# AdaLN block on one core: other places for the low halves, the loads and the end of the attention; modulation by channel

## The edit

The change does the following.

1. Loads and stores. The load of the output weights goes from behind the first modulation products to behind the second low half of the r, k, v weights, into another buffer. In a feed-forward stage the load of the next stage's rows (`xh`) goes behind the first load of W1 and W3 blocks. The output's second tile is stored as soon as its last quarter is added, and its first tile in two halves.
2. Modulation. The four shift and scale vectors are made by channel, with the weights as the stationary operand and silu(c) (4 columns) as the moving one, where before they were made as rows of 512, copied by ScalarE and transposed. The two gates are still made as rows.
3. The start of VectorE. The layer norm statistics of tile 0 go ahead of the decay factors; the maxima of the second and third weights go behind the maxima of the modulation.
4. The output weights' scale and halves. The scale stays in tile 0 but one chunk later, the high and low halves go to tile 1.
5. Low halves of the normalised tiles. In the batches with "w13", `split_n` goes from the start of a tile to behind the tile's second scan.
6. The end of the attention. The batch sums of the last batch go into the output product; the low halves of the first tile of the last pass go between the reads of that product, and the transforms of the next part's first rows go behind the normalisation; the feed-forward part waits for all but the last four reads.
7. In the feed-forward part GpSimd's `combine_h` goes from step 6 to step 5.

```diff
-            sp.wait_ge(mod_ready, 2)
-            sp.dma_start(watt_stage[3], w_att_v[3]).then_inc(watt_in[3], 16)
             sp.dma_start(had, hadamard).then_inc(had_in, 16)
...
                 sp.dma_start(wmod_rest[:, :, 2 * D * i:2 * D * (i + 1)], w_mod_v[:, :, 2 * D * (i + 1):2 * D * (i + 2)]
                              ).then_inc(wmod_in[i + 1], 16)
+            sp.wait_ge(wsplit, 2)
+            sp.dma_start(watt_stage[3], w_att_v[3]).then_inc(watt_in[3], 16)
...
-                if st < NS - 1:
-                    sp.wait_ge(t2_ready, 2 * KC * (st + 1))
-                    for i in range(2):
-                        sp.dma_start(xh[i].rearrange("p a b -> p (a b)"), x1_dram[2 * st + 2 + i]
-                                     ).then_inc(xh_in[i], 16)
                 for half in range(2):
                     hb = 2 * st + half
                     for m in range(HALF):
                         if HALF * hb + m + 3 < NS * HC:
                             load_w13(HALF * hb + m + 3)
+                        if half == 0 and m == 0 and st < NS - 1:
+                            sp.wait_ge(t2_ready, 2 * KC * (st + 1))
+                            for i in range(2):
+                                sp.dma_start(xh[i].rearrange("p a b -> p (a b)"), x1_dram[2 * st + 2 + i]
+                                             ).then_inc(xh_in[i], 16)
...
-                sp.wait_ge(y_done, 16 * (st + 1))
-                for i in range(2):
-                    sp.dma_start(out_tiles[2 * st + i], x1[i]).then_inc(y_out[i], 16)
+                sp.wait_ge(y_done, 16 * (st + 1) - 2)
+                sp.dma_start(out_tiles[2 * st + 1], x1[1]).then_inc(y_out[1], 16)
+                for tp in range(2):
+                    sp.wait_ge(y_done, 16 * (st + 1) - 1 + tp)
+                    sp.dma_start(out_tiles[2 * st][:, 2 * tp:2 * tp + 2], x1[0][:, 2 * tp:2 * tp + 2]
+                                 ).then_inc(y_out[0], 16)
...
-                        if half == 1 and more and it == 6:
+                        if half == 1 and more and it == 5:
                             combine_h(st + 1, 0)
...
-            copy_mod_rows((SA, CA))
...
-                        if c == 1 and prep == "max" and t == 0:
+                        if c == 1 and prep == "max" and t == 1:
                             weight_high(3)
...
-                    if last and t == TPB - 1:
-                        act.wait_ge(state_done, KC * NT)
-                        act.wait_ge(out_done, KC * NT)
-                        for j in range(KC):
-                            modulate2(0, 0, j, bank_gap[j])
...
+            dve.wait_ge(xa_in, 16)
+            ln_statistics(xa, ln_stat, ln_var, 0)
             for c in range(KC):
                 done(nc.vector.tensor_tensor(col(d_tile, c), decay_pow[:, c, T - 1:T], col(dec, c), ALU.mult))
...
-            for i in range(3):
-                weight_peak(col(block_peaks, i), i)
+            weight_peak(col(block_peaks, 0), 0)
             for i in range(2):
                 mod_peak(col(peaks, 1 + i), i)
+            for i in (1, 2):
+                weight_peak(col(block_peaks, i), i)
...
-                    if qkv and wo and t > 0:
+                    if prep == "w2" and t > 0:
                         split_n(n, t)
...
+                            if prep == "w13" and t > 0 and c == 1:
+                                split_n(n, t)
...
                                 if prep == "max" and t == 0:
-                                    output_scale()
+                                    output_peak()
...
+                            if prep == "max" and t == 1 and c == 2:
+                                weight_low(3)
                             if prep == "max" and t == 0 and c == 2:
-                                weight_low(3)
+                                output_scale()
...
-                        split_n(n + 1, 0)
...
+                            if last and t == TPB - 1 and c > 0:
+                                split_n(n + 1, 0, (c - 1,))
+                        if last and t == TPB - 1:
+                            split_n(n + 1, 0, (KC - 1,))
...
-                    pe.wait_ge(mod_copied, v + 1)
+                    pe.wait_ge(wmod_in[v // 2], 16)
+                    weight, first = (wmod_first, SA) if v < GA else (wmod_rest, GA)
                     for c in range(KC):
-                        last = nc.tensor.transpose(ps[bank_mod_t(i)][:, NB * c:NB * (c + 1)],
-                                                   mod_rows[0:NB, v * D + P * c:v * D + P * (c + 1)], ident[0:NB, 0:NB])
+                        at = D * (v - first) + P * c
+                        for k in range(KC):
+                            last = nc.tensor.matmul(ps[bank_mod_t(i)][:, NB * c:NB * (c + 1)], weight[:, k, at:at + P],
+                                                    silu_c[:, NB * k:NB * (k + 1)], start=(k == 0), stop=(k == KC - 1))
                     last.then_inc(modt_ready, 1)
...
-            mod_rows_of((SA, CA), wmod_first, [wmod_in[0], wmod_in[0]])
+            mod_channels((0, 1))
...
-                            mod_rows_of((GA, SB, CB, GB), wmod_rest, [wmod_in[1], wmod_in[1], wmod_in[2], wmod_in[2]])
+                            mod_channels((2, 3))
+                            mod_rows_of((GA, GB))
...
+                            if final and t == TPB - 1 and k == 1:
+
+                                pe.wait_ge(r_read, KC * NT)
+                                sum_means(b, 4)
+                            if final and t == TPB - 1 and k == 2:
+                                sum_spreads(b, 4)
...
-            pe.wait_ge(wo_read, TC * (NT + TPB))
+            pe.wait_ge(wo_read, TC * (NT + TPB - 1))
```

More of the change, by code:

```diff
@@ L109, in adaln_block_kernel @@
         xh = [place(49 + 8 * i, [P, TC, D]) for i in range(2)]
-        xp = [xa, place(24, [P, TC, D])]
+        xp = [(xa[:, 0:2], xa[:, 2:4]), (place(79, [P, 2, D]), place(174, [P, 2, D]))]
         h_sum = place(65, [P, 7, T])
@@ L127, in adaln_block_kernel @@
         watt_stage = [xr[0], xr[1], stage_a.rearrange("p (a b) -> p a b", a=KC),
-                      place(126, [P, KC, D])]
+                      xr[1]]
         ident = place(206, [P, P])
@@ L177, in bank_mod_t @@
         def bank_mod_t(i):
-            return 6 + i if i < 2 else i - 2
+            return 6 + i if i < 2 else i - 1
         def bank_wo(c, t, qkv):
@@ L187, in parts, with chunk @@
             return tile.rearrange("p (i l) t -> p l i t", l=2)
+        def chunk(tile, i):
+            return tile[i // 2][:, i % 2, :] if isinstance(tile, tuple) else tile[:, i, :]
         def ln2_source(st, kk, j):
@@ L427, in phase1 @@
                         else:
-                            sp.wait_ge(r_ready, KC * (NT - 1))
+                            sp.wait_ge(h1_done, KC * NT)
                         i = t - (TPB - 2)
-                        sp.dma_start(xp[i].rearrange("p a b -> p (a b)"), x1_dram[i]).then_inc(xh_in[i], 16)
+                        for h in range(2):
+                            sp.dma_start(xp[i][h].rearrange("p a b -> p (a b)"), x1_dram[i][:, 2 * D * h:2 * D * (h + 1)]
+                                         ).then_inc(xh_in[i], 16)
                     if prep == "max":
@@ L437, in phase1 @@
                         if t >= 2:
-                            sp.wait_ge(mod_ready, 6)
+                            sp.wait_ge(mod_ready, 2)
+                            if t == TPB - 1:
+                                sp.wait_ge(wsplit, 4)
                             sp.dma_start(xr[t - 2], x_tiles[t - 2]).then_inc(xr_in[t - 2], 16)
@@ L505, in _ @@
                 if st > 0:
-                    sp.wait_ge(y_out[0], 16 * st)
+                    sp.wait_ge(y_out[0], 32 * st)
                     sp.wait_ge(y_out[1], 16 * st)
@@ L533, in _ @@
                         load_w2(r)
-                sp.wait_ge(y_done, 16 * (st + 1))
-                for i in range(2):
-                    sp.dma_start(out_tiles[2 * st + i], x1[i]).then_inc(y_out[i], 16)
-            for i in range(2):
-                sp.wait_ge(y_out[i], 16 * NS)
+                sp.wait_ge(y_done, 16 * (st + 1) - 2)
[4 more added lines that the diff above has]
+                                 ).then_inc(y_out[0], 16)
+            sp.wait_ge(y_out[0], 32 * NS)
+            sp.wait_ge(y_out[1], 16 * NS)
         @block.gpsimd
@@ L798, in copy_mod_rows @@
             def copy_mod_rows(vectors):
-                for v in vectors:
-                    act.wait_ge(mod_ready, v + 1)
+                for i, v in enumerate(vectors):
+                    act.wait_ge(mod_ready, i + 1)
                     copy(mod_rows[0:NB, v * D:(v + 1) * D], ps[bank_mod(v)][0:NB, :]).then_inc(mod_copied, 1)
-            copy_mod_rows((SA, CA))
             def weight_high(i):
@@ L852, in high_t, with normalise_batch @@
                 copy(halves[:, 0, 3:7], stage_t.rearrange("p (i q w) -> p i q w", i=4, w=64)).then_inc(prep2_hi, 1)
```

(87 more changed lines are left out.)

## What the kernel has to compute

```python
mod = (silu(c) @ wmod).reshape(4, 6, 1, 512)        # c: 4 x 512, wmod: 512 x 3072
sa, ca, ga, sb, cb, gb = six modulation vectors     # ga, gb: pushed away from zero (0.25)
h = layernorm(x) * (1 + ca) + sa                    # x: 4 x 2048 x 512
r, k, v = sigmoid(h @ Wr.T), h @ Wk.T, h @ Wv.T
d = sigmoid(decay); scale = d ** position
state = cumsum(k * v / clip(scale, 1e-10)) * scale  # along the sequence
out = r * state
normed = (out - mean) * rsqrt(var + eps) * gn_weight + gn_bias   # mean, var over a whole batch
x = x + ga * (normed @ Wo.T)
h = layernorm(x) * (1 + cb) + sb
hidden = fwht(silu(h @ W1.T) * (h @ W3.T))          # 2048 wide
x = x + gb * (hidden @ W2.T)
```

## Baseline

| | |
|---|---|
| time, median of 3 runs | 2651.29 us (2648.02 to 2652.03) |
| the profiled execution: its own time, its span | 2650.61 us, 2648.8 us |
| TensorE busy (matmul) | 2542.9 us, 96% of the span |
| VectorE busy | 1798.3 us, 68% |
| ScalarE busy | 1119.3 us, 42% |
| GpSimd busy | 1012.9 us, 38% |
| TensorE in the slice from 60 to 80 us | busy 14.47 of 20 us |
| TensorE in the slices 250 to 400 and 400 to 550 us | busy 136.15 and 137.08 of 150 us |
| TensorE in the slices 760 to 780 and 800 to 850 us | busy 12.89 of 20, 42.86 of 50 us |

### One profiled run, no edit

How to read it: one execution, slowest core, us unless ns; L and a number is a source line. 1 busy time by engine, 2 the same in 40 slices (tenths; PEclk the granted TensorE clock), 3 DMA queues, 4 the chain that set the end, 5 groups by cost and what they waited for, 6 DMA issues and landing times.

```text
span 2648.8 us, 37384 instructions
## 1 busy us (share of the span) xinstructions
PE 2542.9 (96%) x14480; PEld 1429.9 (54%) x14480; DVE 1798.3 (68%) x2216; ACT 1119.3 (42%) x1618; POOL 1012.9 (38%) x708
## 2 busy tenths in 40 slices
PE   6998998999988999999999999999999999999998
PEld 2344444444433566475665746556475664746656
DVE  7788787787755767566576666757566675766655
ACT  3234435436445535435343443533444353354432
POOL 0114464464446325233423523433343252334223
PEclk8999999999999999999999999999999999999999
DMA  7232334234545423432532343353243235224321
GB/s 269 101 143 88 112 109 166 92 127 151 183 141 231 163 98 110 181 100 105 192 116 88 123 170 102 101 192 110 91 166 125 98 110 189 98 98 162 116 89 62
DMA packets 102549, 348.68 MB, mean 132 GB/s; under 512 B 7140, under 2 KB 22884, under 8 KB 94568
## 3 DMA queue, kind: packets, MB, share of 16 engines
q1 hardware_dynamic: 102376, 346.29, 37.1%
HBM read 286.47 MB, written 59.79 MB: 131 GB/s over the span
## 4 chain that ended last, share of the span: by engine, by line
PE 69%; POOL 4%; DMA 3%; issue 2%; DVE 1%; ACT 1%; POOLq 0%; DVEq 0%; ACTq 0%
PE bank L1728 13%; PE bank L1732 12%; PE bank L1730 12%; PE bank L1804 7%; PE bank L1802 7%; PE bank L1805 7%; DMA arena<-w_scratch 3%; PE bank L1530 2%; PE bank L1528 2%; PE bank L1529 2%; PE bank L1536 1%; POOL arena L688 1%; PE bank L1691 1%; PE bank L1690 1%; PE bank L1689 1%
## 5 line engine op out<-in xcount | busy, mean ns | idle before, releaser
L1728 PE MATMUL bank<-arena 128*128 128x512 f16 x1792 | 680.7, 380 | 23.3 <-DMA arena<-w_scratch 12.3
L1730 PE MATMUL bank<-arena 128*128 128x512 f16 x1792 | 680.6, 380 | 0.0
L1732 PE MATMUL bank<-arena 128*128 128x512 f16 x1792 | 680.4, 380 | 0.0
L751 ACT ACTIVATE arena<-bank 128x512 f32<-128x512 f32 (+1 forms) x502 | 297.4, 597 | 893.8 <-PE bank L1732 719.5
L1802 PE MATMUL bank<-arena 128*128 128x256 f16 x1792 | 488.5, 273 | 0.0
L1805 PE MATMUL bank<-arena 128*128 128x256 f16 x1792 | 488.5, 273 | 0.0
L1804 PE MATMUL bank<-arena 128*128 128x256 f16 x1792 | 488.4, 273 | 0.0
L751 ACT ACTIVATE arena<-arena 128x512 f16<-128x512 f32 (+4 forms) x392 | 356.5, 950 | 151.3 <-POOL arena L722 59.2
L717 POOL TENSOR_TENSOR arena<-arena 128x512 f32<-128x512 f32 x64 | 95.2, 1487 | 653.3 <-DVE arena L1431 454.3
L1528 PE MATMUL bank<-arena 128*128 128x512 f16 x768 | 297.5, 387 | 43.6 <-DVE arena L1322 25.5
L1728 PEld LDWEIGHTS bank<-arena 128*128 128x128 f16 x1792 | 175.6, 98 | 232.5 <-DMA arena<-w_scratch 15.3
(11 more groups left out here) (155 smaller groups left out, 3683.5 us busy)
## 6 DMA issues: line engine op xcount, KB each, us to landing
arena<-w_scratch SPq DMA_DIRECT2D x128, 896.0 KB, 4.6
arena<-w_scratch SPq DMA_DIRECT2D x112, 512.0 KB, 3.3
arena<-x SPq DMA_DIRECT2D x32, 1024.0 KB, 5.4
arena<-x_scratch SPq DMA_DIRECT2D x32, 1024.0 KB, 8.4
x_scratch<-arena SPq DMA_DIRECT2D x16, 1024.0 KB, 3.9
out<-arena SPq DMA_DIRECT2D x16, 1024.0 KB, 5.5
w_scratch<-arena SPq DMA_DIRECT2D x8, 1792.0 KB, 7.0
arena<-w SPq DMA_DIRECT2D x8, 1024.0 KB, 8.1
```

The source lines that it names most:

```text
L751: return nc.scalar.activation(dst, src, ACT.Copy, scale=scale)
L1728: nc.tensor.matmul(psum[:, :], buf[:, kk, 2 * w, :], hop[:, h, 2 * kk, :], start=(first and kk == 0), stop=False, skip_group_check=True)
L1730: nc.tensor.matmul(psum[:, :], buf[:, kk, 2 * w, :], hop[:, h, 2 * kk + 1, :], start=False, stop=False, skip_group_check=True)
L1732: end = nc.tensor.matmul(psum[:, :], buf[:, kk, 2 * w + 1, :], hop[:, h, 2 * kk, :], start=False, stop=(last and kk == 1), skip_group_chec ...
```

## Forecast, written ahead of the run

The prediction took TensorE, busy in 96% of the span, to bound the kernel. Its terms, 16 + 11 + 6 + 4 + 7 + 3 - 4 = 43 us less, gave 2608 us, range 2594 to 2630.

## Timing with the edit

Change in run time: -3.1%.

The kernel after takes 2568.14 us (median of 4 runs, 2567.53 to 2568.68) against 2651.66 us before (4 runs, 2648.02 to 2652.68): a ratio of 0.9687, 95% interval 0.9671 to 0.9704, or 83.5 us less.

The account below looks back on a forecast made before the run.

Parts of the forecast that it names:

- TensorE bounds the kernel, so time can come only from its idle places: Whole kernel: TensorE is busy in 96% of the span, so only its idle places, about 106 us, can give time.
- 16 of 25.5 us back for the k*v product, since the output reads of the tile before still stand ahead: "w13" batches: low halves behind the second scan return 16 us of TensorE's 25.5 us waits; earlier output reads keep the rest.
- 17 us in the feed-forward part: Hidden products: 11 us from W1 and W3 blocks queued behind row loads, 6 us from `combine_h` one step earlier.
- 7 us at the attention's end: Attention's end: batch sums and low halves spread among VectorE's output reads return 7 of 8.9 us waited.
- The last stores, 3 us: Kernel's end: the last stores were issued together; with only half a tile left for the end, about 3 us go.
- The start 4 us longer, the output weights' halves 4 us shorter: Start: small by-channel products and two maxima may add 4 us; output weights' halves out of tile 0 give 4 of 5.5.
- The strongest way to the other side: low halves made later hold GpSimd up in every tile: GpSimd's products and scans held back: 3 us waits in 12 tiles, start 10 us longer; slower given 0.05.
- The 2660 us: Whole kernel's time if later low halves delay GpSimd and the scans and the start grows by 10 us.
- the five waits that it named: TensorE's waits: k*v product 25.5, weight blocks 12.3, ScalarE 8.7, output weights' halves 5.5, attention's end 8.9 us.

## Looking back

### Why the direction was right and the size was not

The main cause of the measured outcome: TensorE, busy in 96% of the time before, lost its waits and with them the low clock that followed them. Of the 82.3 us between the two profiled executions 66.9 us are idle time of TensorE (105.9 to 39.0 us) and 15.4 us are busy time (2542.9 to 2527.5 us). The largest single part are six waits, 25.3 us, in batches 1 and 2. There the f16 low halves stood ahead of VectorE's k*v product and overlapped GpSimd's work on x1, W1 and W3; at the first place the four took 10.7 us where one alone takes 0.69 us, and the product came too late for TensorE. With the low halves put back alone the kernel took 2603.6 us instead of 2568.1; with the low halves moved alone, the kernel before took 2614.0 us instead of 2650.9. When the old order was kept and GpSimd was only made to wait until the low halves were done, the time was 2568.2 us. So the place in the order costs nothing by itself: it cost because the low halves ran beside GpSimd there.

Why the k*v product escapes and the low halves do not: it reads one operand from PSUM and never took over 0.752 us in either trace, while the low halves, the decay product and the scan, which read two operands from SBUF, were stretched to 4.5, 3.6 and 4.8 us beside GpSimd. The Trainium skill says this on its page "SBUF — State Buffer" (section "Who interferes with whom"): a VectorE instruction with two SBUF inputs contends with a GpSimd instruction that reads SBUF, because its second input comes through a read interface that the two engines share, and this shared port pair is an exclusive lock; an instruction with at most one SBUF input (outside the two-port modes) does not contend. The traces agree: at most 0.752 us for the one, up to 4.8 us for the others. No run changed where the k*v product reads its operands from, so this reason rests on the traces and the page.

The steps of the forecast, point by point:

- "TensorE bounds the kernel, so time can come only from its idle places": the idle places were the right ones, but the sentence left out the clock, which the sum put at nothing. After a wait of 6.49 us TensorE started matmuls every 0.43 us instead of 0.215 us for 3.5 us. When, with the low halves put back, the six waits were filled with useless matmuls, the kernel took 2591.8 instead of 2603.6 us, and the granted clock from 228 to 600 us went from 0.96 to 1.00. TensorE's busy time fell by 15.4 us over the whole kernel. The Trainium skill says on its page "TensorE: Matmul & The Clock Gate" (section "What's actually happening") that the lower clock is the default and that activity releases the higher one; that run agrees (0.96 to 1.00 granted).
- "16 of 25.5 us back for the k*v product, since the output reads of the tile before still stand ahead": this is the step that failed most. The reads cost nothing here: at the first place they ended at 246.1 us, well before TensorE began to wait at 250.9, and they still stand ahead of the product in the kernel after, where no wait for it is left. All 25 us came back, and some 12 us of clock with them. The term was 16 us and measured 35.5 (undone alone) to 36.9 (made alone).
- "17 us in the feed-forward part" (11 for loads, 6 for ScalarE): the mechanism was right, the size short. Putting the loads and the sums back alone cost 19.1 us; the stretch in the traces is 25.0 us shorter. The 6 us between are about what the wait for the weight blocks did not return (6.1 of 12.3 us came back); why it did not is open.
- "7 us at the attention's end": one wait of 8.9 us was counted; the order also caused waits of 4.2 and 2.3 us and a lower clock (0.89 granted from 759 to 840 us before, 1.00 in the same work after, from 725 to 787 us). Put back alone, the old order cost 17.9 us.
- "The last stores, 3 us": the end is 4.3 us shorter in the traces. Right, though it was not run by itself.
- "The start 4 us longer, the output weights' halves 4 us shorter": the first r, k, v product starts 5.9 us later (37.1 to 43.0 us), and batch 0 after it is 4.1 us shorter. Right in direction and nearly in size: the 64 small products take 13.79 us where the row products took 9.84, two maxima of 4.61 us now follow them, and the wait of 5.5 us that the output weights' halves were to remove is gone. What the forecast left out is that the modulation by channel costs TensorE time in batch 0 too: over the kernel its products take 32.9 us where the row products and their transposes took 25.2. This part was not undone by itself, so what it is worth is not shown.
- "The strongest way to the other side: low halves made later hold GpSimd up in every tile": GpSimd does wait longer for low halves, 52.1 us in 12 places where it was 33.8 in 6, but no wait of TensorE in the kernel after follows from it; its list of waits has none for the k*v product or for GpSimd. The 2660 us are also not the sum of their own terms: 36 us of waits and 6 us more at the start put 2608 us at 2650, or at 2666 with the 16 us lost besides.

The three orders that were undone one at a time make 35.5 + 19.1 + 17.9 = 72.5 of the 83.5 us; the end's 4.3 us and the start are read from the traces alone.

### What to carry to other kernels

When an instruction on VectorE is several times as long as its twin elsewhere in the same trace, look at what GpSimd does at that moment, and put the instruction that TensorE waits for ahead of those that the overlap stretches, or make GpSimd wait. When a wait of TensorE goes and TensorE bounds the kernel, count the slower matmuls behind it too: here 25 us of waits were worth 36 us. A forecast that adds up waits alone was too low here: the five waits that it named make 60.9 us when counted whole, and the kernel gained 83.5 us.

### What the runs showed of the hardware that was not expected

- Four low halves of 0.69 us each took 10.67 us beside GpSimd, as VectorE came through once per GpSimd instruction: each of the four ended 0.55 us after a GpSimd instruction had ended, whether that one took 1.3 or 4.5 us. In the trace of before this holds, to 0.06 us, for every low half that took over 0.9 us.
- TensorE's granted clock can fall in a stretch in which the profile shows no idle time of the engine. In the kernel after it made 64 products of only 4 columns from 78.42 us on; the granted clock (the third number from the end) by stretch was

```profile
70.00:78.00 8.00, 8.00 (x39) 3.64 (x38) 7.79 (x10) 1.37 (x2) 0.38 (x1) 1.00 0.39 140
78.00:82.00 4.00, 4.00 (x36) 3.86 (x35) 3.67 (x12) 0.69 (x1) 0.63 (x1) 1.00 0.31 92
82.00:92.00 10.00, 10.00 (x38) 6.99 (x38) 9.11 (x16) 0.00 (x0) 2.96 (x3) 0.52 0.45 173
93.00:100.00 7.00, 7.00 (x23) 1.96 (x22) 0.41 (x1) 1.17 (x2) 0.00 (x0) 1.00 0.01 2
```

The profile shows TensorE busy in all of these stretches, and from 82 to 92 us it has about half of its clock. The five other runs with these products show the same there (0.50 to 0.51 granted). The 16 row products behind them took 9.11 us, 0.57 us each on average, where before 32 of the same took 13.90 us, 0.43 us each.
